# Adding up softplus and splitting B in PSUM by TensorE instead of by VectorE, in a four-layer selective scan

## The diff under test

`corrected`, `softplus`, `remainder` and `last_part` leave VectorE, which keeps `excess`. TensorE now adds relu, log and minus excess into the PSUM tile `psc` with float32 matmuls by an identity and a negated identity, six matmuls of 128x512 per tile; ScalarE copies the sum to `delta`. The remainders of the split are made in `psc` likewise, by one float32 and two bf16 matmuls of 128x256 per chunk, and ScalarE copies the parts out. The log goes to an SBUF tile of its own and waits for the exp alone. The places of the pieces among the states move, and two tables are filled once at the start.

```diff
-DELTA_AT = (3, 4)
-PARTS_AT, EXP_AT, CORRECTION_AT, LOG_AT, CORRECTED_AT, SOFTPLUS_AT, DU_AT = 5, 6, 7, 8, 10, 12, 13
+DELTA_AT = (1, 2)
+PARTS_AT, EXP_AT, LOG_AT, CORRECTION_AT, TAKE_AT, DU_AT = 3, 4, 5, 6, 11, 12
+SUM_AT = (6, 6, 7, 8, 9, 9)
-XDBL_AT = [(0, 13), (0, 14), (0, 15), (1, 0), (1, 1), (1, 2)]
-SAVE_AT = [(1, 0), (1, 3)]
-ROWS_STORE_AT, FLAT_AT = (1, 5), (1, 8)
-HI_AT, REST_AT, MID_AT, LO_AT = (1, 11), (1, 13), (1, 14), (2, 0)
-SPLIT_STORE_AT, BC_AT = (2, 3), (2, 6)
+XDBL_AT = [(0, 12), (0, 12), (0, 13), (0, 14), (0, 15), (1, 0)]
+SAVE_AT = [(0, 14), (1, 1)]
+ROWS_STORE_AT, FLAT_AT = (1, 3), (1, 5)
+HI_AT, REST_AT, MID_AT, LESS_MID_AT, LO_AT = (1, 9), (1, 12), (1, 13), (1, 14), (2, 0)
+SPLIT_STORE_AT, BC_AT = (2, 2), (2, 5)
...
 TensorE
+                def add_up(A, term, a):
+                    if term == 0 and a == 0:
+                        pe.wait_ge(sem["relu_ready"], A + 1)
+                        pe.wait_ge(sem["excess_ready"], A + 1)
+                    if term == 1 and a == 0:
+                        pe.wait_ge(sem["log_ready"], A + 1)
+                    mm = pe.matmul(psc[:, HALF[a]], T["less" if term == 2 else "ident"][:, :],
+                                   (relu, log, excess)[term][:, HALF[a]], start=(term == 0), stop=(term == 2))
+                    if term == 2 and a == HALVES - 1:
+                        mm.then_inc(sem["summed"], 1)
+                def remainder(C):
+                    pe.wait_ge(sem["flat_in"], C * 16 + 16)
+                    pe.wait_ge(sem["split_hi"], C + 1)
+                    pe.matmul(psc[:, 0:FLAT], T["ident"][:, :], flat[:], start=True, stop=False, skip_group_check=True)
+                    pe.matmul(psc[:, 0:FLAT], T["less_bf"][:, :], split[:, 0, :], start=False, stop=False,
+                              skip_group_check=True).then_inc(sem["rest_ready"], 1)
+                def less_mid(C):
+                    pe.wait_ge(sem["split_mid"], C + 1)
+                    pe.matmul(psc[:, 0:FLAT], T["less_bf"][:, :], split[:, 1, :], start=False, stop=True,
+                              skip_group_check=True).then_inc(sem["lo_ready"], 1)
...
                         q, t, n = place(s)
+                        after = s // NS + 1
                         if n in DELTA_AT:
                             a = DELTA_AT.index(n)
-                            if a == 0 and t != 1:
+                            if a == 0 and t == 0:
                                 psc_free(C0 * TILES + s // NS)
-                            after = s // NS + 1
+                            if a == 0 and t == 2:
+                                pe.wait_ge(sem["split_lo"], C0 + (q + 2))
                             project_delta(C0 + (q + (t > 0)), after // TILES % BODY_CHUNKS, after % TILES, a)
+                        for j, at in enumerate(SUM_AT):
+                            if n == at:
+                                add_up(C0 * TILES + after, j // HALVES, j % HALVES)
...
+                        if (t, n) == REST_AT:
+                            psc_free(C0 * TILES + after)
+                            remainder(C0 + (q + 1))
+                        if (t, n) == LESS_MID_AT:
+                            less_mid(C0 + (q + 1))
                         reduce(C0, s - REDUCE_LAG)
...
 VectorE
-                def corrected(A):
-                    dve.wait_ge(sem["log_ready"], A + 1)
-                    dve.wait_ge(sem["excess_ready"], A + 1)
-                    dve.tensor_tensor(psc[:], psc[:], excess[:], ALU.subtract).then_inc(sem["log_corrected"], 1)
-                def softplus(A, T_):
-                    dve.wait_ge(sem["log_corrected"], A + 1)
-                    dve.wait_ge(sem["relu_ready"], A + 1)
-                    dve.tensor_tensor(delta[T_ % 2][:], relu[:], psc[:], ALU.add).then_inc(sem["delta_ready"], 1)
-                def remainder(C):
-                    dve.wait_ge(sem["flat_in"], C * 16 + 16)
-                    dve.wait_ge(sem["split_hi"], C + 1)
-                    dve.tensor_tensor(rest[:], flat[:], split[:, 0, :], ALU.subtract).then_inc(sem["rest_ready"], 1)
-                def last_part(C):
-                    dve.wait_ge(sem["split_mid"], C + 1)
-                    dve.tensor_tensor(split[:, 2, :], rest[:], split[:, 1, :], ALU.subtract)\
-                        .then_inc(sem["split_lo"], 1)
...
 ScalarE
                 def logarithm(A):
-                    act.wait_ge(sem["excess_ready"], A + 1)
-                    act.activation(psc[:], ex[:], ACT.Ln, bias=1.0).then_inc(sem["log_ready"], 1)
+                    act.wait_ge(sem["exp_ready"], A + 1)
+                    act.activation(log[:], ex[:], ACT.Ln, bias=1.0).then_inc(sem["log_ready"], 1)
+                def take_delta(A, T_):
+                    act.wait_ge(sem["summed"], A + 1)
+                    act.copy(delta[T_ % 2][:], psc[:]).then_inc(sem["delta_ready"], 1)
...
-                    act.copy(split[:, 1, :], rest[:]).then_inc(sem["split_mid"], 1)
+                    act.copy(split[:, 1, :], psc[:, 0:FLAT]).then_inc(sem["split_mid"], 1)
+                def last_part(C):
+                    act.wait_ge(sem["lo_ready"], C + 1)
+                    act.copy(split[:, 2, :], psc[:, 0:FLAT]).then_inc(sem["split_lo"], 1)
```

More of the change, by code:

```diff
@@ L485, in scan_stage @@
              "state_zeroed gated reduced relu_ready abs_ready exp_ready one_plus_ready excess_ready log_ready "
-             "log_corrected delta_ready du_ready dts_ready flat_in split_hi rest_ready split_mid split_lo "
+             "summed delta_ready du_ready dts_ready flat_in split_hi rest_ready split_mid lo_ready split_lo "
              "split_stored bc_in y_copied y_even y_odd zeroed")
@@ L497, in scan_stage @@
         bdt, na, bc = ring("bdt", 2, (P, TILES)), ring("na", 2, (P, TILES * NS)), ring("bc", 2, (96, CH), BF16)
-        flat, rest = sb("flat", [P, FLAT]), sb("rest", [P, FLAT])
+        flat = sb("flat", [P, FLAT])
         split = sb("split", [P, 3, FLAT], BF16)
@@ L502, in scan_stage @@
         dts = ring("dts", 2, (32, CH))
-        relu, ex, excess = sb("relu", [P, CH]), sb("ex", [P, CH]), sb("excess", [P, CH])
+        relu, ex, log, excess = (sb(name, [P, CH]) for name in ("relu", "ex", "log", "excess"))
         delta, du, ybuf = ring("delta", 2), ring("du", 2), ring("ybuf", 2)
@@ L721, in _ @@
                     project_delta(0, 0, 0, a)
+                for term in range(3):
+                    for a in range(HALVES):
+                        add_up(0, term, a)
+                psc_free(0)
+                remainder(0)
+                less_mid(0)
                 pe.wait_ge(sem["pick_in"], 16)
@@ L729, in _ @@
                         q, t, n = place(s)
+                        after = s // NS + 1
                         if n in DELTA_AT:
                             a = DELTA_AT.index(n)
-                            if a == 0 and t != 1:
+                            if a == 0 and t == 0:
                                 psc_free(C0 * TILES + s // NS)
-                            after = s // NS + 1
+                            if a == 0 and t == 2:
+                                pe.wait_ge(sem["split_lo"], C0 + (q + 2))
                             project_delta(C0 + (q + (t > 0)), after // TILES % BODY_CHUNKS, after % TILES, a)
[L736 to L740, removed]
+                        for j, at in enumerate(SUM_AT):
+                            if n == at:
+                                add_up(C0 * TILES + after, j // HALVES, j % HALVES)
+                        for j, at in enumerate(XDBL_AT):
+                            if (t, n) == at:
+                                if j == 0:
+                                    psc_free(C0 * TILES + after)
+                                project_x(C0 + (q + 1), (q + 1) % BODY_CHUNKS, j // TILES, j % TILES)
+                        if (t, n) == REST_AT:
+                            psc_free(C0 * TILES + after)
+                            remainder(C0 + (q + 1))
+                        if (t, n) == LESS_MID_AT:
+                            less_mid(C0 + (q + 1))
                         reduce(C0, s - REDUCE_LAG)
@@ L817, in _ @@
                 correction(0)
[L818 to L821, removed]
                 per_g = (2 if both_ways else 1) * NCH // BODY_CHUNKS
@@ L834, in _ @@
                                 correction(C0 * TILES + after)
[L835 to L842, removed]
                             scan(C0, body, s, g)
@@ L936, in _ @@
                 logarithm(0)
+                take_delta(0, 0)
                 act.wait_ge(sem["flat_in"], 16)
@@ L939, in _ @@
                 second_part(0)
+                last_part(0)
                 for s in range(AHEAD):
@@ L974, in _ @@
                                 first_part(C0 + (q + 1))
+                            if n == TAKE_AT:
+                                take_delta(C0 * TILES + after, after)
                             if (t, n) == MID_AT:
```

(14 more changed lines are left out.)

## The computation

```python
xs = jnp.stack([x_hw, x_wh, x_hw[:, :, ::-1], x_wh[:, :, ::-1]], axis=1)
x_dbl = jnp.einsum('bkdl,kcd->bkcl', xs, x_proj_w)
dts, Bs, Cs = jnp.split(x_dbl, [DT_RANK, DT_RANK + D_STATE], axis=2)
dts = jnp.einsum('bkrl,kdr->bkdl', dts, dt_proj_w)
delta = jax.nn.softplus(dts + dt_proj_b[None, :, :, None])
...
def step(h, inp):
    u_t, d_t, b_t, c_t = inp
    dA = jnp.exp(d_t[..., None] * A[None])
    h = dA * h + (d_t * u_t)[..., None] * b_t[:, :, None, :]
    y = jnp.einsum('bkdn,bkn->bkd', h, c_t)
    return (h, y)
```

## Where the time went without the edit

| | |
|---|---|
| time, median of 3 runs | 40416.74 us (40403.08 to 40417.79) |
| the profiled execution's own time | 40417.85 us, span 40415.9 us |
| VectorE (DVE) busy | 36697.0 us, 91% of the span |
| GpSimd (POOL) busy | 33869.1 us, 84% |
| TensorE (PE) busy | 30318.0 us, 75% |
| ScalarE (ACT) busy | 18086.7 us, 45% |
| from 3000 to 11000 us, in a scan stage: DVE, POOL, PE, ACT busy | 7796.85, 7513.47, 6292.59, 3899.77 us of 8000 |
| granted TensorE clock in that stretch | 0.89 |

### One profiled run, no edit

One profiled execution on the slowest core, in us unless ns is written; L12 is line 12 of the kernel. 1 busy time (PEld: TensorE's weight loads), 2 busy tenths in 40 slices (PEclk: granted clock), 3 DMA queues, 4 the chain that ended last, 5 costly groups with the idle time before them and its releaser, 6 DMA issues. The chain is left out here.

```text
span 40415.9 us, 336848 instructions
## 1 busy us (share of the span) xinstructions
PE 30318.0 (75%) x65952; PEld 11708.7 (29%) x65952; DVE 36697.0 (91%) x20878; ACT 18086.7 (45%) x26741; POOL 33869.1 (84%) x14276
## 2 busy tenths in 40 slices
PE   3777777777774777777777774777777777776777
PEld 1333333333321333333333321333333333322334
DVE  6999999999967999999999967999999999965994
ACT  3444444444423444444444422444444444423441
POOL 1999999999963999999999962999999999963994
PEclk6888888888876888888888876888888888877886
DMA  4777777777764777777777764777777777765776
GB/s 144 227 228 227 230 227 229 227 227 227 230 229 159 228 228 227 230 227 229 227 228 227 230 226 159 228 226 227 226 227 227 226 227 227 226 236 181 228 228 198
DMA packets 2745395, 8903.18 MB, mean 220 GB/s; under 512 B 436232, under 2 KB 580112, under 8 KB 2731664
## 3 DMA queue, kind: packets, MB, share of 16 engines
q1 hardware_dynamic: 2743056, 8883.57, 70.3%
HBM read 8117.72 MB, written 764.47 MB: 220 GB/s over the span
## 5 line engine op out<-in xcount | busy, mean ns | idle before, releaser
L994 POOL TENSOR_TENSOR gh<-h,csb 128x1024 f32<-128x1024 f32 x9984 | 23413.3, 2360 | 2153.3 <-DVE h L779 2046.8
L707 PE MATMUL psy<-gh,t_ident 128*128 128x512 f32 x39968 | 21174.5, 666 | 217.8 <-ACT ybuf L922 215.1
L779 DVE TENSOR_TENSOR_SCAN h<-decay,state,slot 128x1024 f32<-128x1024 f32 x6864 | 16086.9, 2344 | 674.5 <-DVE slot L757 31.2
L707 PEld LDWEIGHTS psy<-gh,t_ident 128*128 128x128 f32 x39968 | 8409.2, 214 | 10011.9 <-issue 8636.1
L673 PE MATMUL slot<-bc,pick 96*128 96x512 bf16 x13744 | 4980.7, 450 | 7126.7 <-DVE h L779 7051.9
L757 DVE TENSOR_TENSOR slot<-du,slot 128x1024 f32<-128x1024 f32 x6864 | 8283.0, 1207 | 173.4 <-PE slot L673 160.7
L865 ACT ACTIVATE decay<-delta,na 128x1024 f32<-128x1024 f32 x6872 | 7867.8, 1145 | 3.1
L1011 POOL TENSOR_TENSOR bb<-du,bb 128x1024 f32<-128x1024 f32 x3124 | 7357.7, 2355 | 1.7 <-DMA bb<-bcdram 1.3
L775 DVE TENSOR_TENSOR_SCAN h<-slot,state,bb 128x1024 f32<-128x1024 f32 x3120 | 7251.5, 2324 | 0.0
L865 ACT ACTIVATE slot<-delta,na 128x1024 f32<-128x1024 f32 x3120 | 3475.4, 1114 | 6361.0 <-DVE h L779 6347.7
L874 ACT COPY state<-h 128x1 f32<-128x1 f32 x9984 | 1858.5, 186 | 7764.9 <-DVE h L779 6752.0
(11 more groups left out here) (91 smaller groups left out, 14788.4 us busy)
## 6 DMA issues: line engine op xcount, KB each, us to landing
csb<-bcdram SPq DMA_DIRECT2D x6692, 512.0 KB, 4.2
csb<-bcdram SPq DMA_DIRECT2D x6656, 256.0 KB, 4.5
bb<-bcdram SPq DMA_DIRECT2D x2096, 512.0 KB, 5.1
bb<-bcdram SPq DMA_DIRECT2D x2080, 256.0 KB, 5.3
u<-useq SPq DMA_DIRECT2D x212, 1536.0 KB, 8.1
yseq<-ybuf SPq DMA_DIRECT2D x624, 512.0 KB, 6.0
ya<-yseq SPq DMA_DIRECT2D x420, 512.0 KB, 4.3
yb<-yseq SPq DMA_DIRECT2D x360, 512.0 KB, 5.1
```

The lines of the kernel that those rows point to most:

```text
L707: mm = pe.matmul(psy[:, cols], T["ident"][:, :], gh[s % RING][:, cols], start=(n == 0), stop=(n == NS - 1), skip_group_check=True)
L779: dve.tensor_tensor_scan(h[s % RING][:, order], decay[s % DECAY_RING][:, order], slot[s % 2][:, order], first, ALU.mult, ALU.add)\
L994: pool.tensor_tensor(gh[s % RING][:], h[s % RING][:], csb[s % C_RING][:], ALU.mult)\
```

## Forecast, written ahead of the run

VectorE was taken to bound the scan stages: 54.4 us per tile, less 2.4 taken off, plus 0.4 given back, makes 52.4. Over 624 tiles this saves 1.25 ms: 39170 us, range 38950 to 39550.

## Timing with the edit

Run time went down by 1.5%.

The changed kernel takes 39799.04 us (median of 4 runs, 39791.34 to 39804.49), against 40415.76 us for the kernel before: a ratio of 0.9848, 95% interval 0.9831 to 0.9865. It is 617 us faster, or 1.5%; 1247 us had been forecast, and the range ended at 39550 us. With 2% as the least that counts as a change, the time is the same, an outcome that had been given 0.03.

The account below looks back on a forecast made before the run.

Parts of the forecast that it names:

- VectorE sets the pace in the scan: Scan stages: a tile takes 54.4 us; GpSimd idles 3.2 us per tile before its gates, nearly all waiting for VectorE's scan.
- What the change takes off VectorE, 2.4 us per tile: Scan stages, VectorE: two big operations at 0.90 us each give 1.8 us, small ones per chunk an estimated 0.6 us.
- GpSimd's floor of 51.2 us per tile and VectorE's 52.0: Scan stages: GpSimd alone needs about 51.2 us per tile; the change leaves VectorE just above, at 52.0 us.
- 0.4 us per tile given back to late fills and near balance: Scan stages: some TensorE fills come late and two engines are nearly balanced, so 0.4 us is lost: 52.4 us per tile.
- ScalarE, under half busy, takes one more copy at no cost: Scan stages, ScalarE: being under half busy, it takes one more copy; no time was added for it.
- The stated way to end slower: TensorE's queue, blocked on excess and gates, delays fills over 2.4 us per tile; at 3.4 us, 41040 us; slower 0.06.

## Looking back

### Why the prediction was wrong

The main cause of the small gain, shown: two pieces of work for the next tile were put ahead of work that VectorE waits for. One is half of the matmuls that project `delta` (the half projection), which now stands at state 1 ahead of TensorE's fill, the matmul that puts B into the PSUM slot of state 4; the other is ScalarE's relu and abs, ahead of the decay of state 5. The new places alone, with all operations left on VectorE, cost 1056 us (41464.17 against 40408.60 us for the kernel before, timed beside it); with the same places, moving the operations to TensorE and ScalarE gains 41464.17 - 39799.04 = 1665 us. The difference of the two is 609 us, against 617 us measured directly. With both halves of the delta projection at state 2 and ScalarE's decay of state 5 ahead of relu and abs, and all additions kept, the kernel takes 38949.07 us, 850 us less than the changed kernel and 1460 us less than the kernel before. Which of the other moved pieces the rest of the 1056 us belongs to was not tried one by one.

- **VectorE sets the pace in the scan: right.** In the one pair of kernels with equal places, taking work from it gained 1665 us.
- **What the change takes off VectorE, 2.4 us per tile: right, if anything low.** It was 1.8 us for two large operations, at 0.90 us each because a scan otherwise starts 1.34 us after its multiply and 2.24 us after it with an operation between, and an estimated 0.6 us for the small ones. At equal places 1665 us over 624 tiles are 2.7 us per tile. Up to 0.3 us of this may belong to the places: VectorE, with the operations left on it, was busy 160 us more at the new places than at the old. Of these, 73 us are the two remainders; the second took 1304 ns in the median at the new places and 466 ns at the old.
- **GpSimd's floor of 51.2 us per tile and VectorE's 52.0: borne out.** With both pieces moved a tile took 52.1 us, which is 2.3 us less than before, with GpSimd busy 97% of the time. GpSimd was not what held the changed kernel at 53.5 us: it still waited 81.8 us in 2000 us for VectorE's scans.
- **0.4 us per tile given back to late fills and near balance: this step failed.** The changed kernel gave back about 1.5 us: 54.4 less 2.4 is 52.0 us, and from 5000 to 7000 us it took 53.5. VectorE's waits for fills are 44.4 us in these 37.4 tiles, 1.2 us per tile where the kernel before had 0.2, and its waits ahead of the scans of the states whose product GpSimd makes are 0.5 us where it had none; these two make up the 1.5 us. The step priced TensorE's load as a sum (7.7 us of additions per tile against 11.1 us of idle time; they took 224.1 us in the 37.4 tiles, 6.0 us per tile) and blamed the additions for whatever would come late. The additions stand at states 6 to 9, where almost nothing waits: leaving out the matmuls of relu and excess won back only 187 us. What came late was the fill of state 4, behind the half projection moved to state 1: the fill of state 3, the half projection and the reduce (the matmuls that add a gated state into `psy`) took 1.04 + 2.07 + 3.33 us in one such tile, at a granted clock of 0.54; in another, where they took 0.60 + 1.12 + 1.99 us at a clock of 1.00, the multiply of state 4 did not wait. Moving that half to state 2 won 679 us.
- **ScalarE, under half busy, takes one more copy at no cost: incomplete.** No run shows a price of the copy, but relu and abs had moved from state 5 to state 3, where a decay for one of GpSimd's states stands behind them in the same turn. Putting that decay first won 381 us alone and removed the wait of 288.1 us ahead of those scans. The diff showed this move, and the forecast did not cost it.
- **The stated way to end slower, TensorE's queue blocked on excess and the gates, and fills late by over 2.4 us per tile: the symptom came, not the cause.** Fills were late by 1.2 us per tile, but TensorE stood idle only 0.4 us in 2000 us ahead of the addition of relu, the one that waits for excess, and not at all ahead of its reduces; in the tile with the clock of 0.54 it worked without a pause up to the late fill, on the half projection and the reduce.

The 187 us that leaving out the two terms won have no cause shown of their own: the waits for fills fell by 189.3 us and those ahead of the scans by 52.5 us, while 85.5 us of waiting with no releaser named came up before the multiply. With both pieces moved, VectorE still waits 13.0 us in 38.4 tiles for fills, 0.3 us per tile; no run asked where that comes from.

### What to carry to other kernels

When work moves from the limiting engine to one with room, an average of free time is not enough: go through the program order of every engine state by state, and ask of each moved piece what stands behind it and when that is needed. A piece that has slack of its own should stand where the engine's next urgent job is far away. Here a projection at state 2 comes behind the fill of state 4, and the next fill is that of state 6, as GpSimd makes the product of state 5; at state 1 the fill of state 4 is the very next one. Look at the granted clock there too: behind an idle wait the same piece can take nearly twice as long. When a change moves work and places at once, build the places alone: here they cost 1056 us and hid nearly two thirds of a gain of 1665 us.

### What the runs showed of the hardware

TensorE's granted clock told how dear a piece is at a place. Stretches of the changed kernel, two short ones around a tile with a late fill and one of 8000 us (us; PE, PEld, DVE, ACT, POOL busy; granted clock, DMA share, GB/s):

```profile
5044.70:5051.00 6.30, 6.26 (x9) 2.02 (x10) 5.69 (x3) 1.24 (x2) 6.30 (x4) 0.54 0.59 216
5051.00:5057.00 6.00, 6.00 (x17) 2.45 (x15) 4.77 (x3) 5.54 (x8) 4.98 (x3) 1.00 0.64 166
3000.00:11000.00 8000.00, 6903.35 (x16016) 2711.16 (x16014) 7551.95 (x4179) 4088.37 (x6173) 7619.81 (x3285) 0.93 0.76 232
```

In the first stretch, behind an idle wait of 3.17 us, the clock was 0.54 of full speed, so for most of it the lower of its two levels; in the second, behind the 6.3 us of nearly unbroken work of the first, it was 1.00. A half projection, two matmul records of the same size, took 2.07 us in the first and 1.12 us in the second. The Trainium skill, "TensorE: Matmul & The Clock Gate", section "What's actually happening", has two states of this clock, 1.2 and 2.4 GHz. The trace agrees: in the traces of the kernel before and of the changed one every record of the granted clock is 0.5 or 1.0. More work on TensorE partly paid for itself: in the scan the granted clock rose from 0.89 before to 0.93 after, and the float32 matmuls of the reduce fell from a mean of 666 to 633 ns. At equal places the difference is larger: 0.86 and 677 ns with the operations on VectorE, against 0.93 and 633 ns with the additions on TensorE.

The small remainder on VectorE cost far more than its size. The timeline of the kernel before around it:

```profile
5102.99 4.68 POOL L994 TENSOR_TENSOR gh<-h,csb 128x1024 f32<-128x1024 f32 x2
5106.06 1.89 DVE L806 TENSOR_TENSOR rest<-flat,split 128x256 f32<-128x256 f32 x1
5107.61 2.54 POOL L1001 TENSOR_TENSOR du<-delta,u 128x1024 f32<-128x1024 f32 x1
```

The subtract of 128x256 started at 5106.06 in the middle of a GpSimd multiply that ended at 5107.67, and ended 0.28 us after that. Both its inputs are in SBUF. Over the kernel it ran 212 times: 208 times it started while a GpSimd instruction ran and took 1861 to 1905 ns, and the 4 times that none ran it took 418 or 419 ns. The Trainium skill, "SBUF — State Buffer", section "Who interferes with whom", says that a VectorE instruction with two SBUF inputs contends with a GpSimd instruction that reads SBUF, and that the order of issue decides which of the two blocks. The trace agrees, 1882 ns in the median against 418 ns. The other operations taken off VectorE, 128x1024 with one input in PSUM, took 1.21 and 1.22 us and show no such wait, with GpSimd busy 94% of the time.
